# Text up projection: 128 features in the whole array, 64 in paired halves, bias in the gelu

## The edit

The contraction is cut as 128 + 64 features instead of 96 + 96. VectorE writes the last 64 features of the normalised text twice side by side, so that their transpose stands in rows 0 to 63 and in rows 64 to 127. A piece of units takes one matmul over all 128 rows, and then one over 64 rows; the 64-row matmul of an even piece lies in rows 0 to 63 and that of an odd piece in rows 64 to 127, one behind the other in the list and into different banks. Pieces 0 to 3 are one group, 4 and 5 another. The bias is a column that ScalarE adds in the gelu, which is now two instructions of 128x256 for each of three groups. The weights of a layer come in five transfers instead of two.

```diff
-        w1 = sb("w1", [KD + 1, KT, FF])
+        w1 = sb("w1", [128, FF + FF // 2])
+        b1 = sb("b1", [128, FC])
...
+        GELU_OF = ((0, 2), (1, 3), (4, 5))
...
             def gelu(y, c, first=False):
-                act.wait_ge(s_up[c], y + 1)
+                act.wait_ge(s_up[c // 2], y + 1)
...
-                a.activation(f[:, 2 * c:2 * c + 2, :], up_at(y, c).rearrange("p (c t) -> p c t", c=2), ACT.Gelu).then_inc(s_gelu[c], 1)
+                for m in GELU_OF[c]:
+                    i = a.activation(f[:, m, :], up_at(y, m), ACT.Gelu, bias=b1[:, m:m + 1])
+                i.then_inc(s_gelu[c], 1)
...
-                divided_and_shifted(0, y, ln1, lambda u: h1[:, u, :], s_h1)
+                dve.wait_ge(s_scl[0], y + 1)
+                dve.wait_ge(s_rs[0], y + 1)
+                for lo, hi, at in ((0, D, 0), (128, D, D)):
+                    for u in range(2):
+                        i = v.scalar_tensor_tensor(h1[:, u, at:at + hi - lo], n1[:, u, lo:hi], rs[0][:, u:u + 1], ln1[:, 1, lo:hi], ALU.mult, ALU.add)
+                i.then_inc(s_h1, 1)
...
                 else:
                     pe.wait_ge(s_gelu[0], y)
+                    pe.wait_ge(s_gelu[2], y)
...
-            def mlp_up(y, c):
+            def up_first_rows(y, c, keys=True):
...
+                for m in ((0, 1, 2, 3), (4, 5))[c]:
+                    t.matmul(up_at(y, m), w1[:, m * 128:(m + 1) * 128], h1T[:, 0, :], start=(m not in (2, 3)), stop=False)
+
+            def up_last_rows(y, c):
+
+                for m in ((0, 1, 2, 3), (4, 5))[c]:
+                    rows_ = slice(64 * (m % 2), 64 * (m % 2) + 64)
+                    lo = FF + m // 2 * 128
+                    i = t.matmul(up_at(y, m), w1[rows_, lo:lo + 128], h1T[rows_, 1, :], start=False, stop=(m >= 2))
                 i.then_inc(s_up[c], 1)
...
                 if y is not None:
-                    mlp_up(y, 0)
+                    up_first_rows(y, 0)
                 if not last:
                     project_qk4(s + 1)
+                if y is not None:
+                    up_last_rows(y, 0)
                 transpose_probs(s, 4)
-                if y is not None:
-                    mlp_up(y, 1)
                 transpose_probs(s, 5)
                 if y is not None:
-                    mlp_up(y, 2)
+                    up_first_rows(y, 1, not last)
+                    up_last_rows(y, 1)
```

More of the change, by code:

```diff
@@ L150, in program @@
         n2 = sb("n2", [128, 2, D])
-        h1 = sb("h1", [128, 2, D])
+        h1 = sb("h1", [128, 2, 256])
         h1b = sb("h1b", [128, 2, D])
-        h1T = sb("h1T", [KD + 1, KT, 2 * T])
+        h1T = sb("h1T", [128, 2, 2 * T])
         f = sb("f", [128, FC, 2 * T])
@@ L203, in program, with up_at @@
         IMG_AT = (0, 3)
-        def up_at(y, c):
-            return TXT[2] if c == 2 and isinstance(y, int) and y == STEPS - 1 else TXT[(3, 1, 0)[c]]
+        def up_at(y, m):
+            at = (0, 2) if m >= 4 else (3, 1)
+            if m >= 4 and isinstance(y, int) and y == STEPS - 1:
+                return TXT[(2, 0)[m - 4]][:, 0:2 * T]
+            lo = (0, 2 * T)[m in (2, 3, 5)]
+            return TXT[at[m % 2]][:, lo:lo + 2 * T]
+        GELU_OF = ((0, 2), (1, 3), (4, 5))
         def down_at(y):
@@ L274, in program @@
         s_h1, s_h1b, s_h1T_ps, s_h1T = sem("s_h1"), sem("s_h1_with_bias"), sem("s_h1T_psum"), sem("s_h1T")
-        s_up, s_gelu, s_down = sems("s_up_psum", 3), sems("s_gelu", 3), sem("s_down_psum")
+        s_up, s_gelu, s_down = sems("s_up_psum", 2), sems("s_gelu", 3), sem("s_down_psum")
         s_stored = sem("s_result_stored")
@@ L304, in _ @@
             sp.dma_start(low_rows[:], a_["low_rows"]).then_inc(s_ident, 16)
-            weights = (("wqk", s_qk_ps), ("wv", s_v_ps), ("wo", s_wo_ps), ("ln1", s_h1b), ("w1", s_up[2]), ("w2", s_z[1]), ("ln2", s_hid))
+            weights = (("wqk", s_qk_ps), ("wv", s_v_ps), ("wo", s_wo_ps), ("ln1", s_h1b), ("w1", s_gelu[2]), ("w2", s_z[1]), ("ln2", s_hid))
             before = {"ln2": PAIRS, "w2": 1}
             each = {"wqk": 2}
-            landings = {"wqk": 144, "wv": 32, "wo": 32, "ln1": 32, "w1": 32, "w2": 16, "ln2": 16}
+            landings = {"wqk": 144, "wv": 32, "wo": 32, "ln1": 32, "w1": 80, "w2": 16, "ln2": 16}
             def load(name, l):
@@ L313, in load @@
                     sp.dma_start(w2[:], a_["w2"][bass.ds(l, 1)].rearrange("o (c p) d -> p (o c) d", p=128)).then_inc(dma_w[name], 16)
+                elif name == "w1":
+                    for to, rows_, k in ((0, slice(0, KD), 0), (KD, slice(0, 32), 1)):
+                        sp.dma_start(w1[to:to + rows_.stop, 0:FF], a_["w1"][bass.ds(l, 1), rows_, k, :].rearrange("o p m -> (o p) m")).then_inc(dma_w[name], 16)
+                    units = a_["w1"][bass.ds(l, 1), 32:KD, 1, :].rearrange("o p (c e m) -> (o p) c e m", e=2, m=128)
+                    for e in range(2):
+                        sp.dma_start(w1[64 * e:64 * e + 64, FF:].rearrange("p (c m) -> p c m", m=128), units[:, :, e, :]).then_inc(dma_w[name], 16)
+                    bias = a_["w1"][bass.ds(l, 1), KD:KD + 1, 1, :]
+                    sp.dma_start(b1[:], bias.rearrange("o q (c p) -> (o q p) c", p=128), allow_slow_non_contiguous=True).then_inc(dma_w[name], 16)
                 elif name == "wqk":
@@ L324, in load @@
                 else:
-                    dst = {"wv": wv, "wo": wo, "w1": w1}[name]
-                    src = {"wv": a_["wqkv"][:, :, :, 2 * QKP:2 * QKP + D], "wo": a_["wo"], "w1": a_["w1"]}[name]
+                    dst = {"wv": wv, "wo": wo}[name]
+                    src = {"wv": a_["wqkv"][:, :, :, 2 * QKP:2 * QKP + D], "wo": a_["wo"]}[name]
                     for rows_ in (slice(0, KD), slice(KD, KD + 1)):
@@ L415, in with_bias @@
                 pool.wait_ge(s_z[1], y + 1)
-                g.tensor_tensor(h1b[:], h1[:], b2[:].unsqueeze(1).to_broadcast([128, 2, D]), ALU.add).then_inc(s_h1b, 1)
+                g.tensor_tensor(h1b[:], h1[:, :, 0:D], b2[:].unsqueeze(1).to_broadcast([128, 2, D]), ALU.add).then_inc(s_h1b, 1)
             def step(s, first=False, second=False, last=False):
@@ L791, in _ @@
             v.memset(jmv[:], 1.0)
-            for t_ in (hT, aT, h1T, jaT, jx1T):
+            for t_ in (hT, aT, jaT, jx1T):
                 i = v.memset(t_[KD:KD + 1, :, :], 1.0)
@@ L927, in h1T_copy @@
                 if not first:
-                    dve.wait_ge(s_up[2], y)
-                v.tensor_copy(h1T[0:KD, :, :], TXT[1][0:KD, :].rearrange("p (k t) -> p k t", k=KT)).then_inc(s_h1T, 1)
+                    dve.wait_ge(s_up[1], y)
+                v.tensor_copy(h1T[:], TXT[1].rearrange("p (k t) -> p k t", k=2)).then_inc(s_h1T, 1)
             def second_sum(y):
@@ L1344, in mlp_in @@
                 pe.wait_ge(s_h1, y + 1)
-                transposed(h1, TXT[1], T, s_h1T_ps)
-            def mlp_up(y, c):
+                for k in range(2):
+                    for u in range(2):
+                        i = t.transpose(TXT[1][:, (2 * k + u) * T:(2 * k + u + 1) * T], h1[:, u, k * 128:(k + 1) * 128], ident[:])
+                i.then_inc(s_h1T_ps, 1)
+            def up_first_rows(y, c, keys=True):
                 if c == 0:
@@ L1351, in mlp_up @@
                     pe.wait_ge(ok_w["w1"], y + 1)
[L1352 to L1360, removed]
+                else:
+                    if isinstance(y, int) and y == 0:
+                        pe.wait_ge(s_img[0], 1)
+                    else:
+                        pe.wait_ge(s_z[1], y + 1)
+                    if keys:
+                        pe.wait_ge(s_q4, y + 3)
+                        pe.wait_ge(s_k4, y + 3)
+                for m in ((0, 1, 2, 3), (4, 5))[c]:
[5 more added lines that the diff above has]
+                    i = t.matmul(up_at(y, m), w1[rows_, lo:lo + 128], h1T[rows_, 1, :], start=False, stop=(m >= 2))
                 i.then_inc(s_up[c], 1)
@@ L1616, in _ @@
             j_transpose_probs(0, 3)
-            mlp_up(STEPS - 1, 0)
+            up_first_rows(STEPS - 1, 0)
+            up_last_rows(STEPS - 1, 0)
             j_scores(0, 1)
-            mlp_up(STEPS - 1, 1)
             j_transpose_probs(0, 4, 5)
@@ L1643, in _ @@
             j_scores(1, 1)
-            pe.wait_ge(j_va, third(1, 1))
-            mlp_up(STEPS - 1, 2)
             pe.wait_ge(j_va, third(1, 2))
-            pe.wait_ge(s_gelu[1], STEPS)
+            up_first_rows(STEPS - 1, 1, False)
+            up_last_rows(STEPS - 1, 1)
+            pe.wait_ge(s_gelu[2], STEPS)
             j_inputs(2, 4)
```

## The program it belongs to

```python
h = layer_norm(h + a @ Wo[l] + bo[l], ln1_s[l], ln1_b[l])
f = gelu(h @ W1[l] + b1[l])            # W1: 192 x 768
h = layer_norm(h + f @ W2[l] + b2[l], ln2_s[l], ln2_b[l])
```

## The kernel as it stood

| | before |
|---|---|
| time, median of 3 runs | 620.62 us (620.35 to 621.76) |
| profiled execution, its own time | 621.29 us |
| its span in the profile | 619.5 us |
| TensorE matmul busy | 577.1 us (93%) |
| VectorE busy | 365.3 us (59%) |
| ScalarE busy | 360.0 us (58%) |
| GpSimd busy | 176.7 us (29%) |
| granted TensorE clock, mean | 0.964 |

### Profiler output for the unedited kernel

How to read it: one execution, slowest core, us unless ns; L and a number is a source line. 1 busy time by engine, 2 the same in 40 slices (tenths; PEclk the granted TensorE clock), 3 DMA queues, 4 the chain that set the end, 5 groups by cost and what they waited for, 6 DMA issues and landing times. The chain is left out here.

```text
span 619.5 us, 16586 instructions
## 1 busy us (share of the span) xinstructions
PE 577.1 (93%) x6356; PEld 504.7 (81%) x6356; DVE 365.3 (59%) x904; ACT 360.0 (58%) x753; POOL 176.7 (29%) x237
## 2 busy tenths in 40 slices
PE   4897999999999999999999999899889999988996
PEld 3576798898898898898898888687787988976886
DVE  6565576786786686686686686743544435134131
ACT  1235656656656656756756756545774875965730
POOL 5542344344344343343443443311000000000010
PEclk9599999999999999999999999999977999997898
DMA  6960002002102002101002100000000000000000
GB/s 104 250 135 1 2 2 30 0 10 58 51 1 28 0 10 58 51 4 25 0 10 58 51 0 1 2 3 3 3 1 2 3 15 7 3 15 5 2 18 16
DMA packets 36054, 16.00 MB, mean 26 GB/s; under 512 B 24975, under 2 KB 35173, under 8 KB 36010
## 3 DMA queue, kind: packets, MB, share of 16 engines
q1 hardware_dynamic: 35626, 14.59, 10.4%
q0 software_dynamic: 384, 0.79, 0.6%
HBM read 14.37 MB, written 1.01 MB: 25 GB/s over the span
## 5 line engine op out<-in xcount | busy, mean ns | idle before, releaser
L409 POOL TENSOR_TENSOR ps<-ps,mx 128x512 f32<-128x512 f32 x96 | 100.1, 1043 | 178.2 <-DVE mx L854 178.1
L851 DVE TENSOR_TENSOR ps<-banks_s,mask 128x512 f32<-128x512 f32 x96 | 65.4, 681 | 48.4 <-PE banks_s L1287 48.4
L1359 PE MATMUL banks_m<-h1T,w 97*128 97x256 f32 (+1 forms) x384 | 91.4, 380 | 0.8 <-DVE h1T L929 0.8
L547 ACT ACTIVATE pT<-banks_s 128x512 f32<-128x512 f32 x96 | 53.9, 596 | 49.9 <-PE banks_s L1296 49.9
L1033 DVE TENSOR_REDUCE jmx<-banks_s 82x3 f32<-82x492 f32 x64 | 38.4, 659 | 73.3 <-PE banks_s L1474 73.3
L1359 PEld LDWEIGHTS banks_m<-h1T,w 97*128 97x128 f32 (+1 forms) x384 | 70.0, 189 | 10.1 <-DVE h1T L929 1.0
L541 ACT ACTIVATE ps<-ps 128x512 f32<-128x512 f32 x96 | 60.1, 627 | 18.9 <-POOL ps L409 18.8
L1369 PE MATMUL banks_m<-w,f 128*128 128x192 f32 x384 | 68.9, 330 | 0.3 <-ACT f L537 0.3
L854 DVE TENSOR_REDUCE mx<-ps 128x4 f32<-128x512 f32 x96 | 65.8, 686 | 3.3
L1369 PEld LDWEIGHTS banks_m<-w,f 128*128 128x128 f32 x384 | 61.6, 190 | 5.1 <-issue 5.1
L637 ACT ACTIVATE ps<-banks_s,jmx 82x164 f32<-82x164 f32 x192 | 57.0, 400 | 11.8 <-DVE jmx L1033 11.8
(11 more groups left out here) (205 smaller groups left out, 1006.6 us busy)
## 6 DMA issues: line engine op xcount, KB each, us to landing
w<-in_w SPq DMA_DIRECT2D x8, 576.0 KB, 4.1
ln<-in_ln SPq DMA_DIRECT2D x8, 192.0 KB, 2.9
jw<-in_jw SPq DMA_DIRECT2D x2, 576.0 KB
hid<-in_patches SPq DMA_DIRECT2D x1, 864.0 KB
out<-jout SPq DMA_DIRECT2D x8, 96.0 KB
wqk<-in_wqkv SPq DMA_DIRECT2D x8, 72.0 KB
wv<-in_wqkv SPq DMA_DIRECT2D x4, 144.0 KB
hid<-in_conv_w SPq DMA_DIRECT2D x1, 576.0 KB
```

The source lines that it names most:

```text
L409: g.tensor_tensor(ps[i][:], ps[i][:], m, ALU.subtract).then_inc(s_centred, 1)
L547: a.activation(pT[i][:].rearrange("p r t -> p (r t)"), turned_bank(i), ACT.Copy).then_inc(s_pT, 1)
L851: v.tensor_tensor(ps[i][:].rearrange("p (u j) t -> p u j t", u=2), score_bank(i).rearrange("p (u j t) -> p u j t", u=2, j=2), m, ALU.add). ...
L1359: i = t.matmul(up_at(y, c)[:, q * 2 * T:(q + 1) * 2 * T], w1[0:kdim(k), k, m * 128:(m + 1) * 128], h1T[0:kdim(k), k, :], start=(k == 0), s ...
```

## Expected

The prediction took ScalarE's gapless chain to bound the end of each text step and TensorE the joint part. Its sum was 620.6 + 7.1 - 1.3 = 626.4 us, range 622.5 to 631.5 us.

## Timing with the edit

The edit cost 3.4% of the run time.

| | before | after |
|---|---|---|
| time, median | 621.19 us (620.35 to 622.10, 4 runs) | 642.46 us (637.12 to 647.12, 4 runs) |
| ratio after to before | | 1.0335 (95% interval 1.0289 to 1.0382) |
| profiled execution, its own time | 621.29 us | 644.91 us |
| its span in the profile | 619.5 us | 643.1 us |
| granted TensorE clock, mean over the span | 0.964 | 0.936 |

A forecast was written before the change was run, and what follows sets the result against it.

The forecast's parts named there:

- TensorE's work is saved where TensorE doesn't set the end: End of a text step: 1.0 to 1.3 us of TensorE work saved beside ScalarE's chain, only lengthening TensorE's idle time.
- the split gelus lengthen the chain: Text steps: two gelus ahead of ScalarE's second copy add 0.24 us each, 0.47 us a step, 7.1 us over fifteen steps.
- the sixteenth lies in the joint part, where TensorE sets the pace, and gives back about 1.3 us: Last of the sixteen up projections, in the joint part: its saved TensorE work shortens the time by about 1.3 us.
- The rival named for the slow side: Text steps: paired halves don't overlap and delay the gelu table load, some 0.6 us a step more, 635 us; no chance given.

## Looking back

### Why the prediction was right about the text part and wrong about the time

The forecast was 626.4 us (622.5 to 631.5), slower; 642.46 us was measured. The direction and the reasoning on the text part hold; the joint part was mis-sized by 18 us.

**Main cause.** Of the 24 us between the two profiled spans the text steps account for 7.3 us and the joint part for 17.1 us. The granted TensorE clock falls to half in the joint part behind idle times of TensorE, and the change adds two idle times there. Over the 110 us behind the text part the mean clock was 0.94 before and 0.77 after (13 and 51 us at half clock), and the joint part grew from 222.4 to 239.5 us, 16.3 us of it as longer busy time of TensorE for about the same records. With unused matmuls in six idle places of the changed kernel the clock stayed at 1.00 there and the joint part took 222.2 us. The larger effect comes from an order: the sixteenth up projection's first four pieces lie ahead of a group of scores, where two of them lay behind, so that TensorE waits 1.78 us for ScalarE's exponentials. That move alone, made in the old kernel, took it to 632.5 us (ratio 1.0186, 1.0101 to 1.0272). With the four pieces put behind these scores in the changed kernel, and nothing else changed, it went from 642.5 to 629.5 us.

**Right: TensorE's work is saved where TensorE doesn't set the end.** At the end of a text step the scores wait for ScalarE. The wait of their weight load grew from 0.49 to 1.73 us and nothing came earlier. The 64-row pairs do overlap: eight records in 1.13 us, where the same number unpaired took 1.90 us.

**Right: the split gelus lengthen the chain.** 0.47 us a step and 7.1 us in all were forecast from two activations with a per-partition operand that take 0.83 us together. The runs showed 0.47 us (23.14 to 23.61 us a step) and 7.3 us. With the two gelus on the chain back as one instruction each, without their bias, the step took 23.13 us. The Trainium skill, "ScalarE: Activation LUTs", section "What ACT_TABLE_LOAD costs", gives a fixed part for each activation, a further 93 ns for a pointer operand, and 0.833 ns for each column. An estimate from these figures for 256 columns with a bias column is 493 ns; the trace shows 490 ns, the mean of the changed kernel's gelus.

**Wrong: "the sixteenth lies in the joint part, where TensorE sets the pace, and gives back about 1.3 us".** This term came out at +17.1 us. It counted the work of the last up projection and not its place. In the old kernel the second pair of pieces was what TensorE did while others prepared its next input; with all four first pieces pulled ahead of the scores nothing is left there to do. The full diff of the change shows this move, and it should have been read as the removal of a filling. A second wait was in the diff too (`pe.wait_ge(s_gelu[2], y)`): the weighing of the values now waits for the last gelu. In the loop it ends in time; at the hand-over, where no scores lie ahead of the weighing, TensorE stood idle for 2.52 us.

**Missing: the clock.** The forecast had no term for these two waits (1.78 and 2.52 us) and none for the granted clock. The page before had shown the joint part at lower clock in some slices; the range left out that a small wait there may bring more of it. Only 20.5 of the 51 us at half clock lie right behind the two new waits. The longest stretch, 23.9 us, follows a wait of 0.91 us that the old kernel has as well (0.96 us there, with 6.8 us at half clock behind it); it shrank to 3.4 us when the four pieces were put behind the scores. So an early fall seems to change what comes later; how it does was not shown. The rival named for the slow side, pairs that don't overlap, didn't happen.

**Open.** With the two whole gelus (without their bias) and the four pieces behind the scores the kernel took 627.6 us, 7 us over the old kernel on the same chip (620.4 us). Its profile shows 27 us at half clock behind a wait at 464 us that lasts 1.94 us, where the old kernel waits 0.96 us. Whether the remaining 2 us of idle time at the hand-over makes that stretch more likely was not tested. Why the clock falls behind one idle time and not behind another of the same length stays open too.

### What to carry to other kernels

When a change takes or moves work of the busiest engine, ask for each moved call what the engine did with it: work that lay behind a producer and ahead of its consumer was filling a wait, and is worth more than its own length. Split an instruction on a chain of short waits only after pricing the fixed part of each piece: one 128x512 gelu held ScalarE for 0.48 us, two of 128x256 with a bias column for 0.72. And compare the granted clock by slices before comparing busy times; where it differs, filling the idle places with unused matmuls is a quick test of whether waits or the clock cost the time.

### What the runs showed of the hardware

- The granted clock fell to half within 2 us of the end of idle times of 0.9 to 2.5 us, while TensorE was busy for about 90% of the 110 us around them, and how long it stayed there did not follow their length. It stayed for 3.4 us behind 2.52 us of waiting, for 10.2 and 17.1 us behind 1.8 us, for 23.9 us behind 0.91 us, and for 27.3 us behind 1.94 us in three kernels but 3.4 us in a fourth. For most of these stretches TensorE was busy nearly without a break. In the kernel with six places filled, waits of 1.52 and 0.83 us brought no fall, and in the text part neither did an idle time of 1.3 us in every step of 23.6 us.
- Executions of one kernel differ by where the clock falls: the changed kernel took 637.1 us at a mean clock of 0.952 and 644.9 us at 0.936, and the old kernel 616.1 us at 0.978 and 623.7 us at 0.959. The kernel with six places filled and the one with the four pieces behind the scores spread less, 628.0 to 630.8 us each.
- A fall of the clock can shorten the next wait. Seven of the profiled kernels wait for ScalarE's copies ahead of the same scores, those of the third sequence's second half. In three of them (the old, the changed, and the one with the four pieces behind the scores) a half-clock stretch of 6.8 us had just ended, and the wait was 0.91 to 0.98 us. In the other four TensorE had run at full clock up to there, and the wait was 1.94 us.
